# The last stage of a two-layer transformer block: VectorE's order of work, and a 64-row chunk of the down projection written twice

### What is the reference?

```python
def fp4_quant_dequant(x):
    xb = x.reshape(shape[:-1] + (shape[-1] // BLOCK, BLOCK))      # BLOCK = 16
    scale = jnp.max(jnp.abs(xb), axis=-1, keepdims=True) / 6.0
    scale = jnp.maximum(scale, jnp.float32(1e-12))
    idx = jnp.searchsorted(_MID, jnp.abs(xb / scale))
    return (_GRID[idx] * jnp.sign(xb / scale) * scale).reshape(shape)
def fp4_linear(x, w):
    return jnp.einsum('bsk,nk->bsn', fp4_quant_dequant(x), fp4_quant_dequant(w))
...
x = layernorm(x); gate = fp4_linear(x, w_gate); y = fp4_linear(x, w_up)   # 256 -> 704 each
h = silu(gate) * y
out = fp4_linear(h, w_down)                                               # 704 -> 256
```

### What was edited?

VectorE's order in a step was: round, product, low half of x, maxima and scales, low half of h, residual of tile i-5. It is now: round, low half of h, maxima and scales, product of tile i (a step earlier in the count), low half of x for tile i+1, residual of tile i-4. The 64-column chunk of the hidden values is now the first one. GpSimd writes it twice, side by side, so that its transpose has 128 rows; the weights of that chunk hold the high half in 64 rows and, copied there by a DMA at the end of an earlier stage, the low half in the other 64. Two 128-row products then take the place of three 64-row ones. The transposed hidden values are copied and subtracted by one instruction each where there were two.

```diff
+def hidden_rows(c):
+    return slice(0, HALF) if c == 0 else slice(HALF + (c - 1) * P, HALF + c * P)
...
-                    sp.wait_ge(ld_vb, 16 * len(places))
+                    sp.wait_ge(low_done, NGU + 1)
+                    sp.dma_start(wd[0][HALF:P, 0, :].bitcast(FP32), wd[1][0:HALF, 0, :].bitcast(FP32)).then_inc(ld_vb, 16)
+                    sp.wait_ge(ld_vb, 16 * (len(places) + 1))
...
-            nc.gpsimd.tensor_tensor(blocks(span(i, qout[u][:])), blocks(span(i, grid[:])), spread(span(i, scale[u][:])),
+            if valid(i - 1):
+                nc.gpsimd.tensor_tensor(blocks(qout[u][:, 0:HALF]), blocks(grid[:, 0:HALF]), spread(scale[u][:, 0:HALF // BLK]),
+                                        ALU.mult)
+            nc.gpsimd.tensor_tensor(blocks(span(i, qout[u][:, HALF:])), blocks(span(i, grid[:])), spread(span(i, scale[u][:])),
                                     ALU.mult).then_inc(q_done, 1)
...
-                        nc.vector.tensor_tensor(low[:, 0:FULL, :], ps_h[:, 0:FULL * P].rearrange("p (c n) -> p c n", n=P),
-                                                high[:, 0:FULL, :], ALU.subtract)
-                        r = FROWS[-1]
-                        nc.vector.tensor_tensor(low[0:r, FULL, :], ps_h[0:r, FULL * P:FC * P], high[0:r, FULL, :],
+                        nc.vector.tensor_tensor(low[:], ps_h[:, 0:FC * P].rearrange("p (c n) -> p c n", n=P), high[:],
                                                 ALU.subtract).then_inc(hT_low, 1)
...
-                        nc.vector.tensor_tensor(qin[u][:, 0:F], upper, sg[:], ALU.mult).then_inc(h_done, 1)
+                        nc.vector.tensor_tensor(qin[1 - u][:, 0:F], upper, sg[:], ALU.mult).then_inc(h_done, 1)
...
                         if has(i - 2):
                             rounded(dve, i - 2, u)
-                        if valid(i - 1):
-                            product(i - 1, u)
-                        if valid(i):
-                            low_x(i)
+                        if valid(i - 4):
+                            low_h(i - 4, u)
                         if has(i):
                             scales(dve, i, u)
+                        if valid(i):
+                            product(i, u)
+                        if valid(i + 1):
+                            low_x(i + 1)
                         if valid(i - 4):
-                            low_h(i - 4, u)
-                        if valid(i - 5):
-                            residual(i - 5)
+                            residual(i - 4)
...
-                        for c in range(FC):
-                            mm = split_product(nc, ps_y[:, 0:D], [h[0:FROWS[c], c, :] for h in hqT[u]],
-                                               [w[0:FROWS[c], c, :] for w in wd], c == 0, c == FC - 1)
+                        for n, h in enumerate(hqT[u]):
+                            nc.tensor.matmul(ps_y[:, 0:D], h[:, 0, :], wd[0][:, 0, :], start=(n == 0), stop=False)
+                        for c in range(1, FC):
+                            mm = split_product(nc, ps_y[:, 0:D], [h[:, c, :] for h in hqT[u]], [w[:, c, :] for w in wd],
+                                               False, c == FC - 1)
```

More of the change, by code:

```diff
@@ L54 @@
 FC = -(-F // P)
-FROWS = [min(P, F - c * P) for c in range(FC)]
+HALF = F - (FC - 1) * P
+assert 2 * HALF == P
 GU = 2 * F // P
@@ L781, in build @@
             NGU = len(moves)
-            moves += [([dn[:, r, c * P:c * P + FROWS[c]] for r in range(DC)], [w[0:FROWS[c], c, :] for w in wd])
+            moves += [([dn[:, r, hidden_rows(c)] for r in range(DC)], [w[0:HALF if c == 0 else P, c, :] for w in wd])
                       for c in range(FC)]
@@ L1227, in build @@
         pair = lambda name, n: [place(held_c, f"{name}{u}", [P, n]) for u in range(2)]
-        qin, v, big, qout = (pair("q_" + n, W) for n in ("in", "v", "big", "out"))
+        qin, v, big = (pair("q_" + n, W) for n in ("in", "v", "big"))
+        qout = pair("q_out", HALF + W)
         scale, inv = (pair("q_" + n, W // BLK) for n in ("scale", "inv"))
@@ L1650, in build @@
             gate, upper = ps_g[:, 0:F], ps_g[:, F:2 * F]
-            FULL = sum(r == P for r in FROWS)
             FIRST, LO, HI, LAST = -1, BEHIND + 1, T - BEHIND - 1, T + BEHIND
@@ L1677, in low_h @@
                         high, low = hqT[u]
-                        dve.wait_ge(hT_out, 2 * t + 2)
+                        dve.wait_ge(hT_out, t + 1)
                         if not isinstance(t, int) or t >= 2:
                             dve.wait_ge(y_done, t - 1)
-                        nc.vector.tensor_tensor(low[:, 0:FULL, :], ps_h[:, 0:FULL * P].rearrange("p (c n) -> p c n", n=P),
-                                                high[:, 0:FULL, :], ALU.subtract)
-                        r = FROWS[-1]
-                        nc.vector.tensor_tensor(low[0:r, FULL, :], ps_h[0:r, FULL * P:FC * P], high[0:r, FULL, :],
+                        nc.vector.tensor_tensor(low[:], ps_h[:, 0:FC * P].rearrange("p (c n) -> p c n", n=P), high[:],
                                                 ALU.subtract).then_inc(hT_low, 1)
@@ L1735, in transposes @@
                         for c in range(DC):
-                            mm = nc.tensor.transpose(ps_x[:, c * P:(c + 1) * P], qout[u][:, F + c * P:F + (c + 1) * P], ident[:])
+                            mm = nc.tensor.transpose(ps_x[:, c * P:(c + 1) * P], qout[u][:, (FC + c) * P:(FC + c + 1) * P], ident[:])
                         mm.then_inc(xT_done, 1)
@@ L1754, in hidden @@
                         for c in range(FC):
-                            mm = nc.tensor.transpose(ps_h[0:FROWS[c], c * P:(c + 1) * P], qout[u][:, c * P:c * P + FROWS[c]], ident[:])
+                            mm = nc.tensor.transpose(ps_h[:, c * P:(c + 1) * P], qout[u][:, c * P:(c + 1) * P], ident[:])
                         mm.then_inc(hT_done, 1)
@@ L1801, in hidden @@
                             act.wait_ge(y_done, t - 1)
-                        nc.scalar.activation(hqT[u][0][:, 0:FULL, :], ps_h[:, 0:FULL * P].rearrange("p (c n) -> p c n", n=P),
+                        nc.scalar.activation(hqT[u][0][:], ps_h[:, 0:FC * P].rearrange("p (c n) -> p c n", n=P),
                                              ACT.Copy).then_inc(hT_out, 1)
-                        r = FROWS[-1]
-                        nc.scalar.activation(hqT[u][0][0:r, FULL, :], ps_h[0:r, FULL * P:FC * P], ACT.Copy).then_inc(hT_out, 1)
                     def step(i, u):
```

### Where does the old version spend its time?

The page is one execution under the profiler, slowest core; times in us unless marked ns, Lnnn a source line. Parts: engine busy times, 40 slices in busy tenths (PEclk is TensorE's granted clock), DMA queues, the critical chain, the costliest instruction groups (busy, mean ns, idle before and its releaser), DMA issues. The chain is left out here.

```text
span 1048.0 us, 20647 instructions
## 1 busy us (share of the span) xinstructions
PE 950.4 (91%) x6246; PEld 846.2 (81%) x6246; DVE 825.8 (79%) x1602; ACT 408.1 (39%) x869; POOL 362.6 (35%) x307
## 2 busy tenths in 40 slices
PE   7969999977999997774879999999996899999997
PEld 5848999975899996663769999999984788888886
DVE  0769888865888885999957777777777999999985
ACT  3413333332333331223335555455552444444432
POOL 1423333351333333768320100100123544444542
PEclk9879999989999998988879999999997999999999
DMA  9320000000000004000000000000000000000000
GB/s 296 92 49 1 0 0 0 1 1 1 1 0 0 0 1 152 0 0 3 10 1 0 0 0 0 0 0 0 0 2 0 6 21 15 20 15 20 16 21 31
DMA packets 30028, 20.30 MB, mean 19 GB/s; under 512 B 15036, under 2 KB 28716, under 8 KB 29996
## 3 DMA queue, kind: packets, MB, share of 16 engines
q1 hardware_dynamic: 29996, 19.89, 6.7%
HBM read 15.37 MB, written 4.19 MB: 19 GB/s over the span
## 5 line engine op out<-in xcount | busy, mean ns | idle before, releaser
L1361 POOL TENSOR_TENSOR X<-X,crow 128x256 f32 (+1 forms) x32 | 23.4, 732 | 206.0 <-DVE xn L192 206.0
L658 POOL TENSOR_TENSOR pn<-ex,rs 128x1232 f32<-128x1232 f32 x32 | 72.0, 2252 | 57.3 <-DVE rs L607 57.3
L120 PE MATMUL a_ps_s<-M_high,xnT_high 128*128 (+2 forms) x192 | 83.7, 436 | 8.6 <-DVE sc L595 6.7
L1325 POOL TENSOR_TENSOR q_out<-q_grid,q_scale 128x960 f32<-128x960 f32 (+2 forms) x37 | 59.4, 1605 | 83.0 <-DVE q_grid L1315 73.3
L120 PE MATMUL d_ps_g<-wgu_high,xqT_high 128*128 128x512 f32 (+1 forms) x192 | 77.0, 401 | 11.8 <-DVE xqT_low L1673 11.8
L541 PE MATMUL a_ps_y<-VO_high,pT_high 128*128 (+1 forms) x320 | 80.0, 290 | 0.7 <-ACT pT_high L693 0.7
L1297 POOL TENSOR_TENSOR q_v<-q_in,q_inv 128x960 f32<-128x960 f32 (+2 forms) x37 | 61.5, 1662 | 54.4 <-DVE q_inv L1290 54.4
L541 PE MATMUL a_ps_y<-VO_low,pT_high 128*128 (+1 forms) x320 | 77.4, 281 | 0.0
L663 POOL TENSOR_TENSOR X<-X,bo 128x256 f32 (+1 forms) x32 | 23.7, 740 | 151.1 <-DVE xn L192 151.1
L1432 PE MATMUL c_ps_o<-VB,c_pT 128*128 (+4 forms) x640 | 74.2, 272 | 0.0
L1432 PEld LDWEIGHTS c_ps_o<-VB,c_pT 128*128 128x128 f32 (+1 forms) x640 | 74.0, 192 | 0.0
(11 more groups left out here) (222 smaller groups left out, 2909.0 us busy)
## 6 DMA issues: line engine op xcount, KB each, us to landing
X<-in_x SPq DMA_DIRECT2D x4, 1024.0 KB, 8.8
out<-X SPq DMA_DIRECT2D x32, 128.0 KB, 1.7
wnat<-in_ffn_gu SPq DMA_DIRECT2D x1, 1408.0 KB, 7.3
mask<-in_mask_a SPq DMA_DIRECT2D x4, 308.0 KB, 6.0
mask<-in_mask_c SPq DMA_DIRECT2D x4, 308.0 KB, 6.2
WkT<-in_L_WkT SPq DMA_DIRECT2D x2, 512.0 KB, 5.1
WvT<-in_L_WvT SPq DMA_DIRECT2D x2, 512.0 KB, 7.0
Wq<-in_L_Wq SPq DMA_DIRECT2D x1, 1024.0 KB, 9.9
```

The costliest lines, as they stand in the source:

```text
L120: nc.tensor.matmul(out, lh, rh, start=first, stop=False, **kw)
L658: nc.gpsimd.tensor_tensor(by_head(pn[:]), by_head(ex[:]), rs[:].unsqueeze(2).to_broadcast([P, H, NK]), ALU.mult).then_inc(norm_done, 1)
L1325: nc.gpsimd.tensor_tensor(blocks(span(i, qout[u][:])), blocks(span(i, grid[:])), spread(span(i, scale[u][:])), ALU.mult).then_inc(q_done, 1)
L1361: nc.gpsimd.tensor_tensor(X[:, t, :], X[:, t, :], crow[:], ALU.add).then_inc(bias_in, 1)
```

### How fast was the old version?

| what | value |
|---|---|
| median of 3 runs | 1049.85 us (1047.98 to 1050.74) |
| the profiled execution | 1050.04 us, span 1048.0 us |
| busy, whole span | TensorE 91%, VectorE 79%, ScalarE 39%, GpSimd 35% |
| busy in 900 to 920 us (last stage) | TensorE 20.00, VectorE 19.52, ScalarE 9.18, GpSimd 9.62 us |
| busy in 1000 to 1020 us | TensorE 20.00, VectorE 17.43 us |
| granted clock in 1020 to 1048 us | 0.93 of full speed |

### What was expected?

The prediction took VectorE to set the pace in the last stage's full-width steps, busy 19.5 of every 20 us. Its sum was 1050 + 6 + 9 - 1.5 - 0.5 = 1063 us, range 1054 to 1072.

### Did it help?

Run time went up by 0.92%.

The changed kernel took 1057.88 us (median of 4 runs, 1056.89 to 1061.89) against 1048.91 us for the kernel before on the same chips: a ratio of 1.0092, interval 1.0073 to 1.0111. The profiled execution took 1057.54 us, its span is 1055.8 us.

A forecast was written before the change was run, and what follows sets the result against it.

The forecast's parts named there:

- The drain: End of the last stage: rounding, rescaling, transposes, down product and residual become serial for three steps; about +9 us.
- The full-width steps: Last stage: VectorE waits about 0.5 us per step for GpSimd's rescaling, gets back about 0.2; +6 us over some 24 steps.
- sets the pace: Full-width steps of the last stage: VectorE is the limit, busy 19.5 of every 20 us; TensorE's products fit a slightly shorter step.
- the 0.2 us that it took off: Full-width steps: VectorE gets back about 0.2 us by the merged subtraction and a shorter overlap of first rounding with GpSimd's division.
- The start-up: Start of the last stage: the first low half no longer queues behind a rounding; about -1.5 us.
- TensorE's smaller load: Narrow steps at the end: one 64-row product less counts only there; worth under 1 us, -0.5 in the sum.

### Why was the forecast right in direction, and which of its steps missed?

The forecast was 1063 us (1054 to 1072), 13 us slower; measured were 1057.88 us against 1048.91 before, 9 us slower. The main cause of the loss is VectorE's order in the drain, the end of the last stage after the low half of the last tile's input. With nothing else changed but the rounding put ahead of the residual in the steps after the last tile, the changed kernel took 1049.3 us, the same as before (ratio 0.9999, interval 0.9986 to 1.0012). What the change lost elsewhere (4.6 us in the 24 full-width steps, in which a rounding pass has 960 columns) it won back at the start-up of the stage (to the input of tile 5) and in the two narrow steps at its end, where a pass has 704 (5.6 us).

**The drain: the mechanism right, the size too small.** The step of the forecast was that the residual (the addition of a tile's down product to x), moved one step forward, makes rounding, rescaling, transposes, down product and residual serial for three steps, 7 to 9 us each, +9 us in all. The residuals of tiles 28 to 30 end 8.4, 9.1 and 8.3 us after the one ahead of them. From the last product to the last residual, the stretch that the forecast named, it is 31.1 us where it was 19.5: +11.6. With the new order alone, without the doubled chunk, the drain is as long (38.2 us from the last low half of x; 37.0 in the changed kernel, 25.9 before), and with the doubled chunk alone it is not (24.3). The granted clock of TensorE fell to 0.82 in the long drain; with the rounding put back, the same 139 products had 0.93 in 26.2 us. The forecast has no term for the clock; how much of the drain it took was not separated.

**The full-width steps: the size of the wait right, the reading wrong.** The forecast saw that VectorE would wait about 0.5 us for GpSimd's rescaling in each step before it writes the scale, and 0.49 us came. It then added this wait to VectorE's work, took off 0.2 for work saved, and put +6 us on 24 steps (0.3 in 24 steps would be 7.2); +4.6 came. The failed step is that VectorE "sets the pace" by being busy 19.5 of 20 us, so that a wait of VectorE adds to the step. The step is a loop that goes through GpSimd twice: second rounding pass, rescaling, scale, division, first rounding pass. In the kernel before, one turn took 7.42 us, a whole step: second pass 1.16, rescaling 1.83, scale and its inverse 0.98, division 1.83, 1.01 from there to the end of the first pass, and 0.61 in the gaps between them. VectorE's own work stood on this loop only from the second pass to the scale, where it was 0.05 us longer than the way through GpSimd.

The first rounding pass starts before the division is over and ended 1.00 to 1.05 us after it in all 168 full-width passes of the seven traces, whether it started 0.10 or 1.13 us before that end. It took 1.15 us the one time that it began after a division. So some 0.5 of its 1.66 us in the kernel before was waiting that the profile counts as busy. An addition of 0.33 us put onto VectorE ahead of that pass in the changed kernel left the step at 7.534 us against 7.526, and the pass shrank from 1507 to 1182 ns. That run's whole time is 1062.6 us, 4.8 us longer; in its trace 0.2 us of that lies in the full-width steps. On the kernel before the addition was not tried; there the constant 1.0 us after the division is the evidence.

What lengthened the step is the 0.25 us of GpSimd's second operation: with the doubled chunk and the merged copies alone the step is 7.531 us, with the new order alone 7.275, before 7.334. The forecast held this operation at 0.30 us. The 0.26 us that VectorE has less to do ahead of the scale, which it added, lengthened nothing, and the 0.2 us that it took off nearly cancels them. That +6 stands near +4.6 is in part luck. The wait of 0.49 us is no term of its own: with the doubled chunk alone it is 0.24 us and the step as long, and with four scale buffers it is gone and the step fell by only 0.27 us, since the scale then was held until GpSimd's rescaling ended (0.41 us in place of 0.20).

The Trainium skill's page "SBUF — State Buffer", section "Who interferes with whom", says that a VectorE instruction with two SBUF inputs, and also a tensor_scalar in some forms, can be blocked for the whole of a GpSimd instruction, while a tensor_reduce never is. The traces agree: the two-input rounding pass ends 1.0 us after the division, the tensor_scalar ends 0.05 us after the rescaling in the kernel with four scale buffers, and the maxima (a tensor_reduce) take 1.14 us beside GpSimd's rescaling in the kernel after.

**The start-up: right in sign, three times too small.** The forecast gave -1.5 us, since the low half of the first tile no longer queues behind a rounding. That low half came 3.0 us after the last statistics of the stage ahead, 5.0 before: -2.0. The other 2.6 us came in the next five steps, which the forecast left out; from the third to the fourth tile it took 6.22 us where it took 7.76, and the granted clock between 800 and 820 us was 1.00 where it was 0.91. The clock of that stretch is not the main reason: three more kernels with the start-up of the changed one (the rounding put back in the drain, four scale buffers, the addition) had 0.91 there too and took 37.1 to 37.5 us, against 37.0 in the changed kernel and 41.6 before. With the order alone it took 39.2 us, with the doubled chunk alone 41.6. So the order by itself gives half of the 4.6 us, and the other half came only with both parts of the change together; why was not looked into.

**TensorE's smaller load: right to count it only at the end.** Under 1 us was forecast, with 0.5 in the sum, and the two narrow steps took 13.1 us where they took 14.1. In the full-width steps of the changed kernel TensorE idled (168.0 busy of 180.6 us), so one product less bought nothing there.

The parts forecast were +6, +9, -1.5 and -0.5; measured were +4.6, +11.2, -4.6 and -1.0. The forecast had the drain 2 us too small and the other three parts together 5 us too high, so one error hides part of the other.

### What carries over to other kernels?

An engine that is busy 97% of the time need not be the one that sets the pace: look whether its long instructions end a fixed time after another engine's, and add up the closed loop of a step before you weigh work saved or waits added. A new order that is harmless while the pipeline is full can be serial in the drain, so the last steps need a walk of their own, and they may have an order of their own. An operation added to an engine that is half idle still costs nearly its full length if it stands on the loop (here 0.20 of 0.25 us).

### What did the runs show of the hardware that was not expected?

A VectorE instruction that is held back by GpSimd shows as busy, not as idle: the first rounding pass of 960 columns took 1.15 us the one time that it began after GpSimd's division, and 1.39 to 2.14 us when it began 0.39 to 1.13 us before the division's end. In the profile only its duration tells, and that it ends a fixed time after GpSimd's instruction.

Products of 64 rows cost TensorE more than their number. In the kernel with the new order alone, TensorE's timeline at the end of a down product:

```profile
1019.90 0.28 PE L122 MATMUL d_ps_y<-wd_high,hqT_low 128*128 128x256 f32 x1
1020.11 0.38 PE L120 MATMUL d_ps_y<-wd_high,hqT_high 64*128 64x256 f32 x1
1020.33 0.28 PE L121 MATMUL d_ps_y<-wd_low,hqT_high 64*128 64x256 f32 x1
1020.45 0.28 PE L122 MATMUL d_ps_y<-wd_high,hqT_low 64*128 64x256 f32 x1
1020.67 0.88 PE L1755 MATMUL d_ps_h<-ident,q_out 128*128 128x128 f32 x6
```

Products of one shape start 0.12 us apart; the first 64-row one starts 0.21 after the 128-row one ahead of it, the second 0.22 after the first, and the 128-row transposes 0.22 after the last. In the same place of the stage, with the gate and up products ahead of them, the 18 products of a tile took 2.44 us in this kernel (1018.23 to 1020.67) and the 17 of the changed kernel 2.02 (1021.44 to 1023.46): 0.42 us for one product less. The Trainium skill's page "TensorEngine Tiling (Array Packing)", section "Key Properties", says that a change of the tiling mode drains TensorE. The gaps where the row count changes fit that; that a 64-row product counts as another mode was not tested here, and the first of the 128-row products behind 128-row transposes is followed by a gap of 0.20 us too (902.96 to 903.16 in the kernel after), so a change of row count is not the only thing that can widen a gap. Two times 0.42 us is most of the 1.0 us that the two narrow steps at the end gained (14.1 to 13.1 us; 13.0 with the doubled chunk alone, 13.9 with the new order alone), and the full-width steps could not use it.
